# Attention kernel: a pair's first low-key copy placed behind the peak rows

## Chip, cores and metric

The kernel runs on one core of a Trainium2 chip. The metric is device time of one execution in microseconds (us); 1030.94, 1035.48 and 1040.95 us were measured for the kernel before, median 1035.48.

## What is computed

An array of 16 images, 128 channels by 16 x 16 pixels, goes through four layers. The change lies in the attention of the second and the fourth.

```python
x = x + conv3x3(group_norm(x))                        # layer 0
x = x + attention_1(group_norm(x))                    # layer 1: softmax attention, 8 heads of 16, per image
t = tokens(x)
t = t + linear_attention(layer_norm(t))               # layer 2
t = t + experts_top1(layer_norm(t))
t = t + causal_attention(layer_norm(t))               # layer 3, 8 heads of 16
t = t + experts_top2(layer_norm(t))

# inside both softmax attentions
scores = einsum('bhqd,bhkd->bhqk', q, k) * scale      # (causal: + mask)
attn = softmax(scores, axis=-1)
o = einsum('bhqk,bhkd->bhqd', attn, v)
```

## The kernel before

The stages run one after the other: convolution, `attention_stage` with the prefix a1 (layer 1), linear attention, experts, `attention_stage` with the prefix a3 (layer 3, causal), experts, and the combination at the end. The change lies in `attention_stage`, so it acts in a1 and in a3.

**Operands in parts.** The stage goes over 8 pairs of images; a pair q has a first image (p = 0) and a second (p = 1), each of 256 tokens with 8 heads. Queries and keys (o = 0 and o = 1) are each kept as a high part and a low part, so that a product of the two carries more digits. ScalarE writes the high part (`high_part`, L913), VectorE the low part (`low_part`, L764), for both images of a pair at once. SyncE (SP) then copies them inside on-chip memory into `split`, whose buffers have four groups of 16 rows each for queries and for keys: each part of each operand goes to two groups, so it takes two DMAs of 128 KB. That is `spread(q, p)` (L557): eight DMAs for an image, in the order high queries, high keys, low queries, low keys. There are four buffers (`RING`), and `spread` waits at L561 until the buffer's last reader, a `keyed_scores` of two pairs before, has run. From then on a DMA also clears the two peak rows of the buffer (L563).

**Slots.** A slot g is one head of one image; a pair has 16 slots. Every engine runs through the same slots, and `due(g, offset)` tells which pair's step falls in slot g: that of pair q falls in slot 16 q + offset. In a slot TensorE (PE) computes `scores(g)` (L1087) of one head, from all four parts, and `keyed_scores(g - 14)` (L1107) of the head 14 slots back. VectorE takes the largest score of each query (`peaks`, L781). When an image's eight heads are through, PE turns these peaks (`turn_peaks`, L1154, offset 8 or 16), ScalarE writes them negated as a high part (`high_peak`, L923), VectorE the rest as a low part (`low_peak`, L794, offsets 9 and 17), and SP sends each as a row of 8 KB into the same buffer of queries (`send_peaks`, L574), each after waiting for its part (L577). The first `keyed_scores` of an image waits for these two rows (L1100), the first `scores` of an image for all eight copies (L1079). Then come ScalarE's exponentials, the mixing with the values (L1133) and the projection.

**SP's order.** SP is one queue that issues in the order in which its program has the DMAs, and a wait on it holds all that is behind it. In a pair's 16 slots it runs: `send_peaks(q - 1, 1)` of the pair before (offset 17), the first image of the next pair with `spread(q + 1, 0)` (offset -11, slot 5 of the pair in work), `send_peaks(q, 0)` (offset 9), `spread(q + 1, 1)` (offset -3, slot 13). In a3 it also loads answers and expert weights, behind `send_peaks` of second images. The keyed scores of image (q, 0) begin in slot 14 of the pair, the scores of image (q + 1, 0) in slot 16.

Of the kernel before, what the change touches and what calls it, by code (L numbers as in the profile page):

```python
# [7 lines left out]
F32 = mybir.dt.float32  # L8
# [10 lines left out]
PIXELS = SIDE * SIDE  # L19
# [6 lines left out]
HEADS, DH = 8, 16  # L26
# [5 lines left out]
RING = 4  # L32
# [400 lines left out]
def attention_stage(nc, keep, name, weights, causal, router=None, answers=None):  # L433
# [22 lines left out]
    with ExitStack() as ctx:  # L456
        mem = Memory(nc, ctx)

        def sb(label, shape, dtype=F32):
            return mem.sb(f"{name}_{label}", shape, dtype)  # L460
# [4 lines left out]
        def sems(label, n):  # L465
            return mem.sems(f"{name}_{label}", n)
# [19 lines left out]
        parts = [[sb(f"{o}_{h}", [P, PAIR_COLS], F32R) for h in ("high", "low")] for o in "qk"]  # L486
        split = keep.split
# [22 lines left out]
        high_ready, low_ready = sems("high_ready", 2), sems("low_ready", 2)  # L510
        spread_here = [[sems(f"{o}_{h}_here", 2) for h in ("high", "low")] for o in "qk"]
# [20 lines left out]
        def due(slot, offset):  # L532

            q, rest = divmod(slot - offset, SPAN)
            return (q,) if rest == 0 and 0 <= q < PAIRS else ()

        def clears_up_to(image):

            return image // RING + (0 if first else 1)
# [8 lines left out]
        with nc.Block() as block:  # L548
            @block.sync
            def _(sp):  # L550
                def load_answers(q):
                    if q > 0:
                        sp.wait_ge(found_added, q)
                    sp.dma_start(found[:], answers.rearrange("(i p) c -> p i c", p=P)[
                        :, q * PAIR_TILES:(q + 1) * PAIR_TILES, :]).then_inc(found_here, 16)

                def spread(q, p):  # L557

                    buffer = (2 * q + p) % RING
                    if q >= 2:  # L560
                        sp.wait_ge(keyed_ready, (2 * q + p - RING) * HEADS + HEADS)  # L561
                    if clears_up_to(2 * q + p) > 0:
                        sp.dma_start(split[0][PEAK_ROW:PEAK_ROW + 2, buffer, :, :].bitcast(F32),  # L563
                                     keep.zero_row[0:2 * HEADS * IMG_TILES, :]).then_inc(peak_rows_cleared[buffer], 16)
                    for part in range(2):
                        for o in range(2):
                            if p == 0:
                                sp.wait_ge((high_ready, low_ready)[part][o], q + 1)
                            for at in (2 * part + i if o == 0 else part + 2 * i for i in range(2)):
                                sp.dma_start(split[o][at * DH:(at + 1) * DH, buffer, :, :].bitcast(F32),  # L570
                                             parts[o][part][:, p * PIXELS:(p + 1) * PIXELS].bitcast(F32))\
                                    .then_inc(spread_here[o][part][p], 16)

                def send_peaks(q, p):  # L574
                    buffer = (2 * q + p) % RING
                    for row, ready in enumerate((peak_high_ready, peak_low_ready)):
                        sp.wait_ge(ready, 2 * q + p + 1)  # L577
                        sp.dma_start(split[0][PEAK_ROW + row:PEAK_ROW + row + 1, buffer, :, :].bitcast(F32),
                                     peak_parts[:, p, row, :].bitcast(F32)).then_inc(peak_rows[p], 16)

                if answers is not None:
                    load_answers(0)
                if router:
                    router.load(sp)
                if router:
                    router.store_spare(sp)
                for g in slots:
                    for q in due(g, 17):
                        send_peaks(q, 1)
                    if router:  # L590
                        for q in due(g, -46):
                            if q > 0:
                                load_answers(q)
                        for q in due(g, 18):
                            router.load_weights_of(sp, q + 1)
                    for q in due(g, -11):
                        spread(q, 0)
                    for q in due(g, 9):
                        send_peaks(q, 0)
                    for q in due(g, -3):  # L600
                        spread(q, 1)
                if router:
                    router.store_pads(sp, 0)

# [1766 lines left out]
```

## Time and profile before

| What | Value |
|---|---|
| Runs, median of 3 | 1035.48 us (1030.94 to 1040.95) |
| The profiled execution | 1030.51 us, span 1028.6 us |
| Mean granted clock of TensorE | 0.836 |
| PE busy | 723.5 us (70%) |
| VectorE (DVE) busy | 565.6 us (55%) |
| ScalarE (ACT) busy | 475.9 us (46%) |
| GpSimd (POOL) busy | 401.9 us (39%) |
| a1, about | 60 to 280 us of the span |
| a3, about | 580 to 830 us of the span |

The profiled execution lies at the fast end of the runs. Times in the rows count from the start of its span. A line such as L1107 is one of the kernel; in the timeline the number in brackets at the end of a row is the idle time of the engine before it, and what ended that. "SPq" rows are DMAs that SP issues; the time of such a row is that of the issue alone, and "us to landing" is the time from issue to landing.

### The profile page before, as it was taken

The numbers are of one execution on the slowest core, as the hardware profiler recorded it, in microseconds if no ns is written. First come the engines' busy times: TensorE is split into PE (matmuls) and PEld (weight loads), VectorE is DVE, ScalarE is ACT, GpSimd is POOL, SyncE is SP. The second block draws the span as 40 slices with busy tenths as digits, with TensorE's granted clock in tenths as the row PEclk, the third lists the DMA queues.
The fourth block names the chain that finished last, engine by engine and source line by source line (L and its number), as shares of the span: only waits on it lengthen the run. The fifth ranks groups of instructions, "written<-read, shape, count | busy, mean of one in ns | idle before, by whom it ended". The sixth has DMA issues, their size and how long they took to land. (4 is left out here: it accounts for less than half of the span.)

```text
span 1028.6 us, 19969 instructions
## 1 busy us (share of the span) xinstructions
PE 723.5 (70%) x5731; PEld 605.0 (59%) x5732; DVE 565.6 (55%) x1863; ACT 475.9 (46%) x1023; POOL 401.9 (39%) x527
## 2 busy tenths in 40 slices
PE   1335788887847675718993378999999713999933
PEld 0124566665636565517993256787787613999932
DVE  5935666775537677443553254677766350444426
ACT  3611455665623333205661023455555512888824
POOL 3052233441022353333664210114443651888834
PEclk9766889998968778658997568999999855999975
DMA  4039867778016000012213797689895222333217
GB/s 130 0 39 115 90 78 86 89 91 91 4 49 157 11 21 10 21 42 63 73 54 69 92 108 122 109 123 145 130 138 88 70 67 43 96 92 92 82 53 218
DMA packets 111941, 83.59 MB, mean 81 GB/s; under 512 B 23168, under 2 KB 106240, under 8 KB 111872
## 3 DMA queue, kind: packets, MB, share of 16 engines
q1 hardware_dynamic: 103232, 67.72, 42.1%
q0 software_dynamic: 6912, 14.22, 4.4%
q10 hardware_dynamic: 1728, 0.79, 0.3%
q8 instruction: 35, 0.57, 0.3%
q14 instruction: 34, 0.28, 0.1%
HBM read 28.61 MB, written 19.47 MB: 47 GB/s over the span
## 5 line engine op out<-in xcount | busy, mean ns | idle before, releaser
L930 ACT ACTIVATE a_probs<-a_keyed 128x512 f32<-128x512 f32 (+1 forms) x256 | 137.7, 542 | 170.5 <-PE a_keyed L1110 90.8
L1087 PE MATMUL a_score<-k_split,q_split 128*128 128x256 f32 (+1 forms) x512 | 148.1, 363 | 26.9 <-DMA k_split<-a_k_low 23.0
L1107 PE MATMUL a_keyed<-q_split,k_split 128*128 128x256 f32 (+1 forms) x512 | 127.2, 322 | 35.8 <-DMA q_split<-a_peak_parts 35.3
L2104 POOL DMA_INDIRECT m_y_rows<-m_b_y_now,m_b_answer_at x120 | 117.3, 977 | 58.8 <-issue 46.3
L2184 PE MATMUL m_b_h<-m_b_xT,m_b_w_now 128*128 128x128 f32 x960 | 131.5, 282 | 0.6 <-ACT m_b_w_now L2130 0.5
L1087 PEld LDWEIGHTS a_score<-k_split,q_split 128*128 128x128 f32 x512 | 96.0, 210 | 57.4 <-issue 47.0
L2184 PEld LDWEIGHTS m_b_h<-m_b_xT,m_b_w_now 128*128 128x128 f32 x960 | 121.1, 198 | 1.5 <-issue 1.5
L1107 PEld LDWEIGHTS a_keyed<-q_split,k_split 128*128 128x128 f32 x512 | 94.7, 204 | 41.0 <-DMA q_split<-a_peak_parts 37.7
L781 DVE TENSOR_REDUCE a_peak<-a_score 128x2 f32<-128x512 f32 x128 | 86.3, 685 | 52.2 <-PE a_score L1087 52.0
L1745 POOL DMA_INDIRECT m_x_rows<-m_r_rows,m_r_row_to x96 | 95.2, 991 | 44.5 <-issue 25.4
L781 DVE TENSOR_REDUCE a_chunk_peak<-a_score 128x3 f32<-128x384 f32 x128 | 71.0, 554 | 68.8 <-PE a_score L1091 67.7
L2192 PE MATMUL m_b_y<-m_w_down,m_b_hidT 128*128 x640 | 91.1, 276 | 0.3 <-DVE m_b_y_now L2158 0.3
L2142 DVE TENSOR_TENSOR m_b_hidT<-m_b_half,m_b_h 128x256 f32<-128x256 f32 x80 | 33.7, 421 | 87.4 <-ACT m_b_half L2123 87.4
L2192 PEld LDWEIGHTS m_b_y<-m_w_down,m_b_hidT 128*128 128x128 f32 x640 | 80.8, 192 | 0.7 <-issue 0.7
L2130 ACT ACTIVATE m_b_w_now<-m_w_in 128x512 f32 x120 | 75.3, 628 | 8.2 <-issue 3.4
L144 POOL TENSOR_TENSOR a_rstd<-a_moments,minus_half 128x4 f32<-128x4 f32 x24 | 24.6, 1024 | 134.5 <-DVE a_moments L745 134.5
L2176 PE MATMUL m_b_x<-ident,m_b_x_now 128*128 128x128 f32 x120 | 34.1, 284 | 48.2 <-DMA m_b_x_now<-m_x_rows 48.2
L1133 PE MATMUL a_out<-a_probs,a_values 128*32 128x256 f32 (+1 forms) x1024 | 64.7, 372 | 1.3 <-ACT a_probs L930 1.3
L144 POOL TENSOR_TENSOR m_r_rstd<-m_r_moments,minus_half 128x4 f32<-128x4 f32 x16 | 16.5, 1030 | 118.6 <-DVE m_r_moments L1793 68.3
L1091 PE MATMUL a_score<-mask_q,ident_bf 128*128 128x128 bf16 x256 | 61.8, 242 | 0.0
L1110 PE MATMUL a_keyed<-mask_k,ident_bf 128*128 128x128 bf16 x256 | 55.0, 236 | 0.0
L2118 ACT ACTIVATE m_b_xT<-m_b_x 128x128 f32<-128x128 f32 x120 | 32.2, 268 | 42.8 <-PE m_b_x L2176 42.7
(279 smaller groups left out, 1453.1 us busy)
## 6 DMA issues: line engine op xcount, KB each, us to landing
q_split<-a_q_high SPq DMA_DIRECT2D x64, 128.0 KB, 3.8
k_split<-a_k_high SPq DMA_DIRECT2D x64, 128.0 KB, 4.9
q_split<-a_q_low SPq DMA_DIRECT2D x64, 128.0 KB, 5.9
k_split<-a_k_low SPq DMA_DIRECT2D x64, 128.0 KB, 6.8
m_b_x_now<-m_x_rows SPq DMA_DIRECT2D x120, 64.5 KB
m_found<-m_y_rows SPq DMA_DIRECT2D x8, 512.0 KB
xin<-in_x SPq DMA_DIRECT2D x4, 512.0 KB
m_w_in<-in_L_ffn_W SPq DMA_DIRECT2D x1, 2048.0 KB
```

Of the source, the lines that this page charges most:

```text
L781: nc.vector.tensor_reduce(to, score_bank[n % 2][:, 0:width].rearrange("p (q k) -> p q k", q=chunks), AXIS.X, ALU.max).then_inc(peaked, 1)
L930: nc.scalar.activation(probs[:, n % HEADS, 0:width], keyed_bank[n % 2][:, 0:width], ACT.Exp, scale=DH ** -0.5).then_inc(probs_ready, 1)
L1087: last = nc.tensor.matmul(bank[:, start:stop], split[0][:, buffer, h, tile * P:(tile + 1) * P], split[1][:, buffer, h, 0:keys], start=True ...
L1091: last = nc.tensor.matmul(bank[:, stop - P:stop], keep.ident_bf[:], keep.mask_q[:], start=False, stop=True)
L1107: last = nc.tensor.matmul(cols, split[1][:, buffer, h, k * P:(k + 1) * P], split[0][:, buffer, h, after:PIXELS], start=True, stop=not causal)
L1110: last = nc.tensor.matmul(cols[:, 0:P], keep.ident_bf[:], keep.mask_k[:], start=False, stop=True)
L1133: last = nc.tensor.matmul(out_bank[p][j * QUAD:(j + 1) * QUAD, half * PIXELS + after:(half + 1) * PIXELS], values[:, q % 2, p * IMG_TILES ...
L1745: pool.indirect_dma_start(out=self.x_rows, out_offset=bass.IndirectOffsetOnAxis(ap=self.row_to[:, k, j:j + 1], axis=0), in_=self.rows[:, k ...
L2104: pool.indirect_dma_start(out=y_rows, out_offset=bass.IndirectOffsetOnAxis(ap=answer_at[i][:], axis=0), in_=y_now[i][:], in_offset=None)\
L2130: nc.scalar.activation(w_now[i % STAGED][:], staged_source(expert, i), ACT.Copy)\
L2184: last = nc.tensor.matmul(bank_h[i % 2][:, cols], w_now[i % STAGED][:, cols], xT[i][:], start=True, stop=True)
L2192: last = nc.tensor.matmul(bank_y[i % 2][:, 0:P], hidT[i][:, j * P:(j + 1) * P], w_down[:, expert(i), j, :].rearrange("p e c -> p (e c)"), ...
```

## The change

`spread` no longer copies the low keys; it does high queries, high keys and low queries, six DMAs. The two DMAs of the low keys are issued by the new function `spread_part` (which `spread` calls for the other three too). For a second image it is called right behind `spread`, so the order stays as it was. For a first image it is called at offset -7 and no longer at -11: in SP's order that is right behind `send_peaks(q - 1, 0)`, which falls in the same slot.

```diff
-                    for part in range(2):
-                        for o in range(2):
-                            if p == 0:
-                                sp.wait_ge((high_ready, low_ready)[part][o], q + 1)
-                            for at in (2 * part + i if o == 0 else part + 2 * i for i in range(2)):
-                                sp.dma_start(split[o][at * DH:(at + 1) * DH, buffer, :, :].bitcast(F32),
-                                             parts[o][part][:, p * PIXELS:(p + 1) * PIXELS].bitcast(F32))\
-                                    .then_inc(spread_here[o][part][p], 16)
+                    for o, part in ((0, 0), (1, 0), (0, 1)):
+                        spread_part(q, p, o, part)
+
+                def spread_part(q, p, o, part):
+                    buffer = (2 * q + p) % RING
+                    if p == 0:
+                        sp.wait_ge((high_ready, low_ready)[part][o], q + 1)
+                    for at in (2 * part + i if o == 0 else part + 2 * i for i in range(2)):
+                        sp.dma_start(split[o][at * DH:(at + 1) * DH, buffer, :, :].bitcast(F32),
+                                     parts[o][part][:, p * PIXELS:(p + 1) * PIXELS].bitcast(F32))\
+                            .then_inc(spread_here[o][part][p], 16)
...
                     for q in due(g, 9):
                         send_peaks(q, 0)
+                    for q in due(g, -7):
+                        spread_part(q, 0, 1, 1)
                     for q in due(g, -3):
                         spread(q, 1)
+                        spread_part(q, 1, 1, 1)
```

## Rows read from the trace of the kernel before

**Rows 1.** The page, part 1: busy us, share of the span, instructions of each engine.

```profile
PE 723.5 (70%) x5731; PEld 605.0 (59%) x5732; DVE 565.6 (55%) x1863; ACT 475.9 (46%) x1023; POOL 401.9 (39%) x527
```

**Rows 2.** Waits of PE in 60:280, then 580:830: us in total, times, longest.

```profile
PE a_keyed L1107 <- DMA q_split<-a_peak_parts: 24.0, 7, 4.8
...
PE a_keyed L1107 <- DMA q_split<-a_peak_parts: 11.3, 6, 4.8
```

**Rows 3.** Timeline of PE, both stages: start us, us, line, operation, [idle before <-releaser].

```profile
100.69 0.79 PE L1107 MATMUL a_keyed<-q_split,k_split 128*128 128x256 f32 x2 [2.29 <-DMA q_split<-a_peak_parts]
...
102.13 0.63 PE L1087 MATMUL a_score<-k_split,q_split 128*128 128x256 f32 x2
...
125.32 0.80 PE L1107 MATMUL a_keyed<-q_split,k_split 128*128 128x256 f32 x2 [4.80 <-DMA q_split<-a_peak_parts]
...
150.87 0.50 PE L1107 MATMUL a_keyed<-q_split,k_split 128*128 128x256 f32 x2 [3.03 <-DMA q_split<-a_peak_parts]
...
164.10 0.40 PE L1107 MATMUL a_keyed<-q_split,k_split 128*128 128x256 f32 x2
...
201.52 0.51 PE L1107 MATMUL a_keyed<-q_split,k_split 128*128 128x256 f32 x2 [3.13 <-DMA q_split<-a_peak_parts]
...
204.32 0.50 PE L1087 MATMUL a_score<-k_split,q_split 128*128 128x256 f32 x2
...
249.96 0.79 PE L1107 MATMUL a_keyed<-q_split,k_split 128*128 128x256 f32 x2 [4.48 <-DMA q_split<-a_peak_parts]
...
610.00 0.58 PE L1107 MATMUL a_keyed<-q_split,k_split 128*128 128x256 f32 x1 [4.81 <-DMA q_split<-a_peak_parts]
...
637.09 0.58 PE L1107 MATMUL a_keyed<-q_split,k_split 128*128 128x256 f32 x1 [3.46 <-DMA q_split<-a_peak_parts]
...
781.33 0.38 PE L1107 MATMUL a_keyed<-q_split,k_split 128*128 128x256 f32 x1 [1.15 <-DMA q_split<-a_peak_parts]
```

**Rows 4.** Timeline of SP's DMA issues around pair 2 of a1, columns as above.

```profile
138.52 1.23 SPq L570 DMA_DIRECT2D q_split<-a_q_high  x2
...
141.10 1.25 SPq L570 DMA_DIRECT2D q_split<-a_q_low  x2
...
143.68 1.23 SPq L578 DMA_DIRECT2D q_split<-a_peak_parts  x2
...
157.23 1.19 SPq L578 DMA_DIRECT2D q_split<-a_peak_parts  x2
```

**Rows 5.** DMA issues in 137.7:146, then 147.4:158: KB each, us to landing.

```profile
q_split<-a_q_high SPq DMA_DIRECT2D x2, 128.0 KB, 3.5
...
q_split<-a_q_low SPq DMA_DIRECT2D x2, 128.0 KB, 5.7
...
q_split<-a_peak_parts SPq DMA_DIRECT2D x2, 8.0 KB, 6.4
...
q_split<-a_peak_parts SPq DMA_DIRECT2D x2, 8.0 KB, 2.8
```

**Rows 6.** Timeline of DVE in pair 2 of a1.

```profile
143.16 0.28 DVE L794 SCALAR_TENSOR_TENSOR a_peak_parts<-a_out,a_peak_parts 16x128 fp32r<-16x128 f32 x1 [0.33 <-ACT a_peak_parts L923]
...
149.42 0.40 DVE L754 TENSOR_SCALAR a_xh<-a_in,a_moments,a_rstd 128x128 f32<-128x128 f32 x1
```

**Rows 7.** Stretches behind waits: us, busy (instructions) by engine, granted clock, DMA share, GB/s.

```profile
125.32:131.32 6.00, 6.00 (x34) 4.44 (x35) 1.74 (x4) 2.41 (x5) 2.30 (x2) 0.50 1.03 97
150.87:156.87 6.00, 6.00 (x43) 4.38 (x43) 2.29 (x4) 2.08 (x4) 1.63 (x2) 0.72 1.15 114
...
201.52:207.52 6.00, 5.78 (x51) 4.56 (x51) 3.47 (x7) 3.62 (x8) 2.81 (x3) 1.00 1.16 116
...
249.96:255.96 6.00, 6.00 (x39) 4.76 (x39) 1.89 (x3) 1.56 (x3) 0.88 (x1) 0.62 1.07 101
...
637.09:644.09 7.00, 7.00 (x46) 5.57 (x46) 1.87 (x6) 2.05 (x5) 0.97 (x1) 0.54 1.01 120
```

**Rows 8.** Waits of SP's queue in 580:830: us in total, times, longest.

```profile
SPq L578 <- ACT a_peak_parts L923: 29.9, 8, 9.7
```

## The prediction

> **What bounds the kernel now.** I read the views in this order: the page for the shares, the waits of TensorE (PE) in the two attention stages, the timeline of PE around each long wait, then the queue of SyncE (SP) and its landings behind the wait that repeats. The page gives PE 723.5 us busy of 1028.6, more than any other engine [rows 1]. In the two stages that the change touches (a1 from about 60 to 280 us, a3 from about 580 to 830 us) PE is idle for little but one thing: the first `keyed_scores` of an image waits for the peak rows, 24.0 us in 7 waits in a1 and 11.3 us in 6 waits in a3 [rows 2]. In a1 all seven stand at the first image of a pair, one in each of pairs 0 to 6: 2.29 us in pair 0, then 4.80, 3.03, two that share 6.3 us, 3.13 and 4.48 [rows 3]. In a3 pairs 0 and 1 wait 4.81 and 3.46 us; of the 3.0 us that remain, 1.15 stand at a second image (781.33), which the change leaves alone [rows 3]. Between these waits PE goes from one matmul to the next, so time given back at one is time of the stage, and a stage passes it on whole to what follows.
>
> Why the rows are late is seen in SP's queue. In pair 2 of a1 SP issues high queries at 138.52, low queries at 141.10 and the peak rows at 143.68, each as a group of two DMAs; the low keys are the group between the last two, at about 142.4 [rows 4]. Counted from the issue, landing takes 3.5 us, 5.7 us and, for the peak rows, 6.4 us; the peak rows of the second image, with less in front of them, need 2.8 us [rows 5]. So 8 KB take 6.4 us because 1 MB lies ahead in the same queue. Its pace: low queries land at 141.10 + 5.7 = 146.8, high queries at 138.52 + 3.5 = 142.0, which is 4.8 us for two groups of 2 x 128 KB, 2.4 us a group. The low keys, which the next image's `scores` wants only two slots later, hold the peak rows up for 2.4 us.
>
> **The change part by part.** No instruction, byte or wait is added. In pairs 1 to 7 of both stages the two DMAs of the first image's low keys go behind the two DMAs of the peak rows; those of pair 0 and of all second images keep their place.
>
> *The peak rows.* SP comes to them one group earlier, at 142.4. They are not quite there: VectorE starts on the low part at 143.16, as soon as the high part is done, and needs 0.28 us [rows 6]. SP so waits until about 143.2 and 143.4 for the two. They land behind the low queries, 2.4 us before the 150.87 at which PE now goes on, so at about 148.5. The bounds of this term: nothing, if order in the queue did not set the order of landing, and 3.4 us, if the queue's lag fell by another 1.0 us with it. I take 2.4, since landings grow by one such step from group to group.
>
> Sum of the waits: each wait of pairs 1 to 6 in a1 is longer than 2.4 us, so 6 x 2.4 = 14.4; pair 0 there has 2.29 to give, of which 1.4 arrive (next paragraph); a3 gives 2 x 2.4 = 4.8 in pairs 0 and 1, and 3.0 - 1.1 = 1.9 in its short ones. Together 22.5 us.
>
> *The low keys.* They are issued about 2 us later, at 144.4, but the queue still has low queries to move then, so they land one place later, where the peak rows land now (150.87). What waits for them is the next image's first `scores`. From the resumed `keyed_scores` to it PE needs 204.32 - 201.52 = 2.80 us at full clock [rows 3]; 148.5 + 2.8 = 151.3 is half a microsecond after they landed. That is what is late next, and close. In pair 0 of a1 less lies between, 102.13 - 100.69 = 1.44 us [rows 3], so PE cannot pass the low keys' landing at 100.69 there and gains 1.4 us, not 2.29. In the later pairs of a3, where PE does not wait, low keys some 1 to 2 us later still come before their slot.
>
> *Second images and other engines.* The second image's rows are issued from 157.23 on and land 2.8 us later, both by 160.6, while PE asks for them at 164.10 [rows 3 to 5]: a slack of 3.5 us. When PE arrives up to 3.8 us sooner (2.4 and 1.4 by the clock, below), a few tenths of a new wait can appear; I take 1.0 us off for all pairs. VectorE, which reduces the scores, ends what it has at 149.42 + 0.40 [rows 6], before PE needs it again at 151.3.
>
> *The clock.* After some waits PE runs at half its granted clock (1.2 GHz) before it returns to 2.4 GHz. The mean over the 6 us behind the wait is 0.50, 0.72 and 0.62 in three stretches of a1 and 0.54 over 7 us in a3, but 1.00 behind the wait of 3.13 us [rows 7]. With one more like the second (pair 3), the time at half clock is 6.0 + 3.4 + 3.4 + 4.6 + 6.4 = 23.8 us (twice one minus the mean, times the length). Six us at half clock hold 34 PE instructions, at full clock 51 [rows 7]: a third of that time is lost, 7.9 us; were PE exactly half as fast, it would be 11.9. I take 0.4 of it, 9.5 us. The waits that are left, 4.80 - 2.4 = 2.4 us and less, are shorter than the 3.13 us behind which the clock stayed up, so I count all of it as won; the bound below is nothing of it.
>
> [...]
>
> Sum: 22.5 + 9.5 - 1.0 = 31.0 us. The profiled execution took 1030.51 us, which leaves 999.5. It lies 5.0 us under the median of the runs, near their fastest; pauses of 3.03 and 3.13 us that end with and without a slow stretch are a reason why executions differ. I carry 3 of the 5 us and predict 1003.
>
> **The rivals.** *The slow stretches stay.* The waits shrink, but PE still drops to half clock at what is left. For it: a pause of 3.03 us at 150.87 was enough. Against it: 3.13 us at 201.52 was not [rows 3, 7]. The gain is 22.5 - 1.0 = 21.5, and the time 1009 by the profile, 1012 with the 3 us.
>
> *The low keys become the wait.* A gap in the queue behind the peak rows makes them land, say, 1.5 us later than I think. With a margin of 0.5 us that costs 1.0 us at each of some ten waits: 1013 us. For it: the small margin. Against it: low keys issued at 144.4 need 3.5 us if nothing is ahead [rows 5], so they are at hand at 147.9, before the peak rows have landed.
>
> *The change doesn't do what it says.* The 6.4 us are the lag of any DMA, not the queue ahead; the waits stay and the time is that of before, 1030 to 1035. Against it stand the 2.8 us of the same rows at a second image [rows 5]. The Trainium skill, DMA: Bandwidth & Descriptors, section Specifications, states a fabric ceiling of 435 GB/s; by it a group of 256 KB is worth an estimated 0.6 us, nine such waits give 5.4 us, and the kernel stays within 1%. The trace has 2.4 us a group, so this gets little.
>
> *Slower.* SP now waits for the peaks before it issues low keys. If the peaks of a first image came late, the low keys would come after PE's need. The point: two DMAs into an empty queue need 3.5 us, and 1.2 more for the second; `scores` wants them at 150.87 + 2.80 = 153.7, so an issue after 149.0 loses, 4.6 us after the one I expect. SP's longest wait for peaks in a3 is 9.7 us [rows 8]; were it one at a first image, and each of 14 pairs like it, each would lose 5.1 us, 71 us in all, and the time would be near 1100. Against it: in pair 2 that wait comes to about one microsecond.
>
> **How the numbers follow.** The forecast gets 0.62, the slow stretches 0.20, the low keys 0.08, no effect 0.06, slower 0.04. The forecast's own range is 996 to 1010. The whole range, 992 to 1019, takes in the next two cases: its lower end has eight waits shrunk by 3.4 us and the clock's 11.9, 1003 - 8 - 2.4; its upper end both weak cases in part, and all 5 us of the median. A measurement of this kernel can tell about 1% from no change: under 1025 is faster, over 1046 slower. The first three cases are faster, all but 0.02 of them: 0.88. Same 0.08, slower 0.04.
>
> **What would show it.** `keyed_scores`' wait for peak rows should fall from 24.0 to about 8 us in a1 and from 11.3 to under 5 in a3, the longest to about 2.4. The peak rows of first images should land about 5 us after their issue, and PE's clock behind the waits of pairs 1 to 6 should be 1.00. Wrong would be: `scores` waiting for low keys in most pairs, more than tenths of a microsecond at second images, a clock of 0.5 to 0.7 as now behind shorter waits, or SP held for over 2 us at the peaks of first images.

## The result, and the profile after

| | before | after |
|---|---|---|
| Median of the runs shown together | 1038.22 us (4 runs) | 1002.05 us (4 runs, 1000.99 to 1007.25) |
| Ratio to before, 95% interval | | 0.9684 [0.9651, 0.9718] |
| Profiled execution, span | 1030.51, 1028.6 us | 1000.99, 999.1 us |
| Mean granted clock of TensorE | 0.836 | 0.847 |

The page after, part 1, and the row of `keyed_scores` in its part of costliest groups (busy us, mean ns; idle time before it and what ended it):

```profile
PE 716.1 (72%) x5731; PEld 597.8 (60%) x5732; DVE 565.3 (57%) x1863; ACT 475.7 (48%) x1023; POOL 401.9 (40%) x527
...
L1113 PE MATMUL a_keyed<-q_split,k_split 128*128 128x256 f32 (+1 forms) x512 | 123.9, 315 | 14.2 <-DMA q_split<-a_peak_parts 13.6
```

Instructions are as many as before [rows 1]; PE is busy 7.4 us less with them, since more of them ran at the higher clock. Over the whole span the waits for peak rows are 13.6 us; before, the two stages had 24.0 + 11.3 = 35.3 [rows 2]. By stage, from the waits of PE after, first in 60:280, then in 550:810:

```profile
PE a_keyed L1113 <- DMA q_split<-a_peak_parts: 9.6, 7, 2.7
PE a_score L1093 <- DMA k_split<-a_k_low: 7.5, 1, 7.5
...
PE a_score L1093 <- DMA k_split<-a_k_low: 15.1, 1, 15.1
...
PE a_keyed L1113 <- DMA q_split<-a_peak_parts: 4.0, 3, 2.1
```

The answer to [rows 2]: 24.0 became 9.6 in a1, 11.3 became 4.0 in a3. The waits of `scores` for low keys are one in each stage, at its start, which no order of later copies touches. The timeline of PE after, against [rows 3]; pair 0 of a1 comes first, then pairs 1 to 6, the second image of pair 6, and a3:

```profile
98.10 0.63 PE L1113 MATMUL a_keyed<-q_split,k_split 128*128 128x256 f32 x2
...
99.62 0.77 PE L1093 MATMUL a_score<-k_split,q_split 128*128 128x256 f32 x2
...
120.99 0.50 PE L1113 MATMUL a_keyed<-q_split,k_split 128*128 128x256 f32 x2 [2.73 <-DMA q_split<-a_peak_parts]
141.59 0.50 PE L1113 MATMUL a_keyed<-q_split,k_split 128*128 128x256 f32 x2 [0.86 <-DMA q_split<-a_peak_parts]
...
144.40 0.50 PE L1093 MATMUL a_score<-k_split,q_split 128*128 128x256 f32 x2
...
163.01 0.50 PE L1113 MATMUL a_keyed<-q_split,k_split 128*128 128x256 f32 x2 [0.72 <-DMA q_split<-a_peak_parts]
185.30 0.51 PE L1113 MATMUL a_keyed<-q_split,k_split 128*128 128x256 f32 x2 [1.59 <-DMA q_split<-a_peak_parts]
206.76 0.51 PE L1113 MATMUL a_keyed<-q_split,k_split 128*128 128x256 f32 x2 [0.79 <-DMA q_split<-a_peak_parts]
229.19 0.50 PE L1113 MATMUL a_keyed<-q_split,k_split 128*128 128x256 f32 x2 [1.56 <-DMA q_split<-a_peak_parts]
239.73 0.50 PE L1113 MATMUL a_keyed<-q_split,k_split 128*128 128x256 f32 x2 [1.33 <-DMA q_split<-a_peak_parts]
...
587.75 0.58 PE L1113 MATMUL a_keyed<-q_split,k_split 128*128 128x256 f32 x1 [2.06 <-DMA q_split<-a_peak_parts]
611.98 0.39 PE L1113 MATMUL a_keyed<-q_split,k_split 128*128 128x256 f32 x1 [0.75 <-DMA q_split<-a_peak_parts]
```

Pair 0 of a1 no longer waits at all, and the next image's `scores` (99.62, and 144.40 in pair 2) begin with no idle time. The timeline of SP's queue after, in pair 2 of a1, against [rows 4]:

```profile
133.99 1.24 SPq L573 DMA_DIRECT2D q_split<-a_q_low  x2
136.06 1.19 SPq L581 DMA_DIRECT2D q_split<-a_peak_parts  x2
137.29 1.23 SPq L573 DMA_DIRECT2D k_split<-a_k_low  x2
140.41 0.66 SPq L563 DMA_DIRECT2D q_split<-zero_row  x1
```

SP is held between 133.99 + 1.24 = 135.23 and 136.06, 0.8 us, until the peaks are there. Landings of the DMAs issued in 128.9:137.2 (KB each, median us to landing), against [rows 5]:

```profile
q_split<-a_q_low SPq DMA_DIRECT2D x2, 128.0 KB, 5.6
q_split<-a_peak_parts SPq DMA_DIRECT2D x2, 8.0 KB, 4.9
```

Stretches behind the waits after (us, busy and instructions by engine, granted clock, DMA share, GB/s), against [rows 7]: pairs 1 and 2 of a1, the stretch before pair 0's wait in a3, the one behind it, and pair 1 of a3:

```profile
120.99:126.99 6.00, 5.69 (x46) 4.13 (x46) 3.73 (x8) 4.04 (x8) 3.70 (x3) 1.00 1.16 119
141.59:147.59 6.00, 5.78 (x51) 4.55 (x51) 4.59 (x11) 3.71 (x9) 2.80 (x3) 1.00 0.94 121
...
581.00:588.00 7.00, 4.95 (x24) 4.12 (x23) 4.13 (x9) 1.36 (x2) 0.93 (x1) 0.50 0.86 120
587.75:594.75 7.00, 7.00 (x39) 6.45 (x40) 2.60 (x8) 1.64 (x5) 1.27 (x1) 0.57 1.09 106
611.98:618.98 7.00, 7.00 (x72) 6.22 (x72) 3.33 (x11) 3.15 (x8) 1.27 (x1) 1.00 0.97 125
```

The clock is 1.00 behind the waits of all six pairs 1 to 6 of a1 and of pair 1 of a3. Behind pair 0 of a3 it is 0.57, but PE was at half clock before that wait already (0.50 in 581:588).

Where the 29.5 us of the span went is read from three marks: the first matmul of the stage behind a1, the first `scores` of a3, and VectorE's last division in a3. Timeline rows, before:

```profile
301.57 1.09 PE L1451 MATMUL l_bank_x<-ident,l_w_raw 128*128 128x128 f32 x4 [1.95 <-PEq L47]
...
587.05 0.44 PE L1087 MATMUL a_score<-k_split,q_split 128*128 128x128 f32 x1 [15.01 <-DMA k_split<-a_k_low]
...
814.82 0.42 DVE L805 TENSOR_TENSOR a_heads_out<-a_out,a_rden 128x256 f32<-128x256 f32 x1
```

and after:

```profile
281.74 1.09 PE L1457 MATMUL l_bank_x<-ident,l_w_raw 128*128 128x128 f32 x4 [1.95 <-PEq L47]
...
567.57 0.44 PE L1093 MATMUL a_score<-k_split,q_split 128*128 128x128 f32 x1 [15.10 <-DMA k_split<-a_k_low]
...
785.28 0.42 DVE L811 TENSOR_TENSOR a_heads_out<-a_out,a_rden 128x256 f32<-128x256 f32 x1
```

Up to the end of a1 19.8 us are won, from there to a3 0.3 lost (285.48 became 285.83), in a3 10.1 won (227.77 became 217.71), and nothing behind it. The waits explain 14.4 us in a1 and 7.3 in a3, 21.7 together. They leave 8.2 us in the two stages. PE's busy time, in which the waits do not count, fell by nearly as much there: from 181.0 to 176.0 us in a1 and from 205.9 to 202.9 in a3, for as many matmuls, while the granted clock rose from 0.88 to 0.91 and from 0.93 to 0.95. So that part is put down to the clock; the run `fill` below raises the clock without moving a copy.

### The profile page after: what moved, and what is told of

It reads as the page before. It is cut to its first block and busy times, and to the rows that moved or that the text cites. A ratio compares the mean times of both kernels' runs of the same rounds, so it can differ in the third digit from the quotient of the medians.

```text
span 999.1 us, 19969 instructions
## 1 busy us (share of the span) xinstructions
PE 716.1 (72%) x5731; PEld 597.8 (60%) x5732; DVE 565.3 (57%) x1863; ACT 475.7 (48%) x1023; POOL 401.9 (40%) x527
## 5 line engine op out<-in xcount | busy, mean ns | idle before, releaser
L1113 PE MATMUL a_keyed<-q_split,k_split 128*128 128x256 f32 (+1 forms) x512 | 123.9, 315 | 14.2 <-DMA q_split<-a_peak_parts 13.6
L1093 PEld LDWEIGHTS a_score<-k_split,q_split 128*128 128x128 f32 x512 | 93.8, 205 | 56.5 <-issue 45.8
L1113 PEld LDWEIGHTS a_keyed<-q_split,k_split 128*128 128x128 f32 x512 | 91.9, 198 | 19.0 <-DMA q_split<-a_peak_parts 15.6
L144 POOL TENSOR_TENSOR a_rstd<-a_moments,minus_half 128x4 f32<-128x4 f32 x24 | 24.6, 1024 | 135.3 <-DVE a_moments L751 135.3
L1139 PE MATMUL a_out<-a_probs,a_values 128*32 128x256 f32 (+1 forms) x1024 | 62.6, 362 | 1.3 <-ACT a_probs L936 1.3
```

Of the source, the lines that this page charges most:

```text
L1093: last = nc.tensor.matmul(bank[:, start:stop], split[0][:, buffer, h, tile * P:(tile + 1) * P], split[1][:, buffer, h, 0:keys], start=True ...
L1113: last = nc.tensor.matmul(cols, split[1][:, buffer, h, k * P:(k + 1) * P], split[0][:, buffer, h, after:PIXELS], start=True, stop=not causal)
L1139: last = nc.tensor.matmul(out_bank[p][j * QUAD:(j + 1) * QUAD, half * PIXELS + after:(half + 1) * PIXELS], values[:, q % 2, p * IMG_TILES ...
```

## The experiments

All times are medians. The waits in the table are those of PE in a1 and in a3, in us; "keys" are waits of `scores` for low keys apart from that at the start of a stage. In `fill` idle matmuls take up most of the waits for peak rows, so its 1.5 and 4.0 do not say that the rows came earlier. Kernels that were measured together share their runs of the kernel before, whose medians were 1037.73 us (first four), 1035.57 (next four), 1039.08 (two) and 1039.98 (last).

| Run | us | Ratio to before [95%] | Peak rows, a1 / a3 | Keys, a1 / a3 |
|---|---|---|---|---|
| before | 1038.22 | 1 | 24.0 / 11.3 | 0 / 0 |
| after | 1002.05 | 0.9684 [0.9651, 0.9718] | 9.6 / 4.0 | 0 / 0 |
| a1_only | 1019.72 | 0.9818 [0.9770, 0.9867] | 7.8 / 11.8 | 0 / 0 |
| one_behind | 1023.97 | 0.9872 [0.9827, 0.9917] | 15.2 / 7.9 | 0 / 0 |
| low_queries | 1005.07 | 0.9681 [0.9637, 0.9725] | 8.2 / 4.2 | 0 / 0 |
| both_low | 1017.66 | 0.9811 [0.9766, 0.9856] | 4.6 / 1.1 | 4.3 / 4.6 |
| late_keys | 1007.96 | 0.9711 [0.9660, 0.9761] | 9.5 / 4.5 | 0 / 0 |
| second_too | 1003.32 | 0.9664 [0.9614, 0.9714] | 7.6 / 4.2 | 0 / 0 |
| fill | 1024.74 | 0.9877 [0.9824, 0.9930] | 1.5 / 4.0 | 0 / 0 |
| act_peaks | 1048.32 | 1.0104 [1.0069, 1.0140] | 17.8 / 16.7 | 0 / 0 |
| keys_behind_wait | 1036.68 | 0.9988 [0.9959, 1.0018] | 5.3 / 3.5 | 10.1 / 14.5 |
| fill_pair_0 | 1026.09 | 0.9867 [0.9814, 0.9920] | 9.9 / 3.0 | 0 / 0 |
| three_behind | 1005.47 | 0.9673 [0.9641, 0.9706] | 6.1 / 1.1 | 1.9 / 1.8 |

**Does each stage win its own part?** The changed kernel, with a3 in the old order:

```diff
-                    for q in due(g, -7):
+                    for q in due(g, -7 if first else -11):
                         spread_part(q, 0, 1, 1)
```

> The low keys of first images go behind the peak rows in a1 alone; a3 keeps the order of before. Theory (each stage gains by its own shorter queue): a1's 19.8 us of the 29.5 us of span come back, near 1011 by the profile and 1014 by the median; waits for peak rows 9.6 us in a1, 11.3 in a3. Rival (a3 gained because it began at another time, not by its own order): a3's waits fall too, towards 4 us, and the time is near 1003.

The waits of a1 fell (7.8 us) and those of a3 stayed (11.8). The first matmul behind a1 came at 284.09 us, 17.5 earlier than before, while a3 from its first `scores` took 803.68 - 575.16 = 228.52 us, 227.77 before. So a3 does not win by anything that a1 passes on. At 1019.72 us the kernel is slower than expected: the part between the stages, which holds nothing of the change, took 575.16 - 284.09 = 291.07 us here and 285.48 before. In the other kernels it is 287.5 to 289.7, leaving out `fill_pair_0`, which adds matmuls there. Why it varies stays open; it bounds what single profiled executions can tell.

**Is it the bytes ahead?** Half of them moved, then the low queries in place of the low keys:

```diff
# one_behind: one DMA of the low keys stays ahead
-                def spread_part(q, p, o, part):
+                def spread_part(q, p, o, part, copies=range(2)):
...
                         spread(q, 0)
+                        spread_part(q, 0, 1, 1, (0,))
...
-                        spread_part(q, 0, 1, 1)
+                        spread_part(q, 0, 1, 1, (1,))
# low_queries
-                    for o, part in ((0, 0), (1, 0), (0, 1)):
+                    for o, part in ((0, 0), (1, 0), (1, 1) if p == 0 else (0, 1)):
...
-                        spread_part(q, 0, 1, 1)
+                        spread_part(q, 0, 0, 1)
```

> Only one of the two low-key DMAs of a first image goes behind the peak rows. Theory (each 128 KB ahead of the peak rows costs 1.2 us): waits lie halfway, about 16 us in a1 and 7.5 in a3, some slow stretches of TensorE remain, and the time is 1012 to 1017. Rival (what counts is that SP reaches the peak rows sooner, not the bytes ahead): near 1005. Rival (the last transfer ahead decides, whatever its size): 1030 or more.

> In place of the low keys the low queries of first images go behind the peak rows; the low keys keep the place ahead. Theory (bytes in the queue alone count): as the changed kernel, 1002 within 4 us, waits for peak rows 9 to 10 us in a1. Rival (the peak rows, which go into the queries' buffer, wait for transfers into the same buffer, or the keys' copies are the slow ones): over 10 us apart from the changed kernel.

One DMA less ahead of the rows gives waits of 15.2 and 7.9 us, near the middle between 24.0 and 9.6, and 11.3 and 4.0. The time, 1024 us, missed its expectation by 7 us: the wait of pair 1 is still 3.73 us and that of pair 1 in a3 2.67, and behind both, as in [rows 7], PE runs slowly (one_behind):

```profile
123.15:129.15 6.00, 6.00 (x36) 4.29 (x37) 1.75 (x4) 2.48 (x6) 2.31 (x2) 0.59 1.15 113
...
626.53:633.53 7.00, 7.00 (x44) 5.57 (x45) 1.87 (x6) 2.06 (x5) 0.98 (x1) 0.52 1.13 117
```

So here about half the waits did not give back half the clock's part. With the low queries behind the rows the kernel cannot be told from the changed one: 0.9681 against 0.9684. Which operand is moved makes no difference, how much is ahead does. All copies that were moved are DMAs of 128 KB, so no run tells their bytes from their number.

**Can more go behind the rows?** First three DMAs, then all four of the low parts:

```diff
# three_behind: one DMA of the low queries follows too
-                        spread_part(q, p, o, part)
+                        spread_part(q, p, o, part, range(1 if (p, o, part) == (0, 0, 1) else 2))
...
                     for q in due(g, -7):
+                        spread_part(q, 0, 0, 1, (1,))
                         spread_part(q, 0, 1, 1)
# both_low
-                    for o, part in ((0, 0), (1, 0), (0, 1)):
+                    for o, part in ((0, 0), (1, 0), (0, 1))[:2 if p == 0 else 3]:
...
                     for q in due(g, -7):
+                        spread_part(q, 0, 0, 1)
                         spread_part(q, 0, 1, 1)
```

> The changed kernel, with one of the two DMAs of the low queries behind the peak rows as well, so three DMAs and not two. Theory: the waits for peak rows shrink by another half group, 1.2 us, where they are as long (7 us less over both stages), the low keys land 0.5 to 1 us later and still inside their margin of about 1.7 us, so scores waits at most at the first pairs; SP's queue runs dry for about 0.6 us, which costs each pair a few tenths behind it. Time 996 to 1003. Rival (what made four DMAs behind the rows lose was not the size but any hole in the queue): new waits for low queries and low keys in most pairs and 1007 to 1013.

> Low queries and low keys of first images both go behind the peak rows: 512 KB less ahead of them and not 256. Theory: first images' waits for peak rows fall by another 2.4 us, so to almost nothing; the low parts, issued later, land about when scores wants them, which gives part of it back; 996 to 1000. Rival (the low parts become the wait): waits of scores for low parts of over 1 us in most pairs and 1005 or more.

`both_low` missed its expectation by some 20 us; the rival's 1005 or more came. The waits for peak rows are nearly gone, but others have come. SP's queue and, behind it, PE and VectorE in pair 2 (timelines of the three engines):

```profile
135.15 1.26 SPq L573 DMA_DIRECT2D k_split<-a_k_high  x2
139.72 1.20 SPq L581 DMA_DIRECT2D q_split<-a_peak_parts  x2
140.97 1.23 SPq L573 DMA_DIRECT2D q_split<-a_q_low  x2
142.25 1.25 SPq L573 DMA_DIRECT2D k_split<-a_k_low  x2
...
145.41 1.16 PE L1187 MATMUL a_out<-a_wo,a_oT 128*128 128x128 f32 x8 [0.76 <-ACT a_oT L973]
...
155.93 0.75 DVE L777 SCALAR_TENSOR_TENSOR a_q_low<-a_in,a_bias_qk,a_q_high 128x512 fp32r<-128x512 f32 x1 [0.88 <-DMA q_split<-a_q_low]
...
156.73 1.16 PE L1074 MATMUL a_in<-a_wv,a_xnT 128*128 128x128 f32 x8 [0.84 <-DVE a_q_low L777]
```

SP issues nothing from 136.41 to 139.72, 3.3 us, while it waits for the peaks. All that stands behind comes that much later: the low keys, but also the second image's low queries, whose buffer VectorE must have free before it writes the next pair's low part, and PE waits for VectorE. Such waits for `a_q_low` come six times in a1, 6.1 us in all; after the change there were two, 2.4 us. PE's waits for ScalarE's `a_oT`, one of them shown, grew as well, from 3.0 to 6.8 us in a1, and PE is busy 5.7 us longer there at a granted clock of 0.88 for 0.91. `three_behind` shows where it turns: its waits for peak rows are 3.5 and 2.9 us shorter than the changed kernel's, 1.9 and 1.8 us of waits for low keys have come, and the ratio, 0.9673, is the same. Its time lies 2.5 us above its expectation.

**How much margin have the low keys?** The prediction said half a microsecond. Two edits delay them:

```diff
# late_keys
-                    for q in due(g, -7):
-                        spread_part(q, 0, 1, 1)
                     for q in due(g, -3):
+                        spread_part(q, 0, 1, 1)
                         spread(q, 1)
# keys_behind_wait: inside spread, behind the wait for the buffer and the clearing DMA; due(g, -7) is gone
+                    if p == 1 and q > 0:
+                        spread_part(q, 0, 1, 1)
                     for o, part in ((0, 0), (1, 0), (0, 1)):
                         spread_part(q, p, o, part)
...
                         spread(q, 0)
+                        if q == 0:
+                            spread_part(q, 0, 1, 1)
```

> As the changed kernel, but the low keys of a first image are issued only at offset -3, right ahead of the second image's copies: some 3 us later. Theory (the low keys' margin is 1 to 2 us): scores waits for low keys by about 1 us in each of the pairs of a1, and the time is 1008 to 1016. Rival (the margin is wide): 1002 as the changed kernel.

> The low keys of first images are really issued later here: SP first waits for the second image's buffer and clears its peak rows, so in pair 2 they leave at about 141.0 us and not at 137.29. Theory (the changed kernel has a margin of about 1.7 us, not 0.5): two DMAs into a queue that has run empty land about 4.7 us after the issue, at 145.7, and scores asks at 144.4, so scores waits some 1.3 us in each pair of the first attention stage, 8 us there, and up to as much in the second; the peak rows' waits stay as in the changed kernel. Time 1010 to 1018. Rival (the margin was half a microsecond, as predicted): 3.7 - 0.5 = 3.2 us at each of 14 pairs, 45 us, and the time would be near that of before. Third (low keys are not needed as early as that): no waits, 1002.

`late_keys` did not do what was meant. SP knows nothing of slots: it issues in program order and stops only at waits, and no step of SP stands between offsets -7 and -3. The program is the changed kernel's, in its order too, and its 0.9711 shows how far two measurements of one thing lie apart: 0.3% of the time.

`keys_behind_wait` has the delay: SP issues the low keys 5.1 us after the peak rows, and 1.2 us after them in the changed kernel. The second image's copies go back by one group with them. The timelines of SP and PE in pair 2:

```profile
137.91 1.19 SPq L583 DMA_DIRECT2D q_split<-a_peak_parts  x2
142.98 1.23 SPq L575 DMA_DIRECT2D k_split<-a_k_low  x2
...
147.78 0.48 PE L1095 MATMUL a_score<-k_split,q_split 128*128 128x256 f32 x2 [1.55 <-DMA k_split<-a_k_low]
```

`scores` went on 4.8 us after the issue; it had asked 147.78 - 1.55 - 142.98 = 3.25 us after it. In the changed kernel it asks 144.40 - 137.29 = 7.1 us after the issue and waits for nothing. Were the landing as quick there, the margin would be 2.3 us; the low queries and rows ahead take some of it. The price in this pair was near the expected one (1.55 us for 1.3), the sum was not: 1037 us for 1010 to 1018. That is the time which the rival with a margin of half a microsecond gave, but it is not made up in the rival's way, of 3.2 us at each of 14 pairs: the waits are 10.1 us in a1 and 14.5 in a3, at six pairs each, with 3.0 us the longest. In a1 the clock stays at 1.00 behind all six, and PE's waits for `a_oT` grow there from 3.0 to 6.8 us. In a3 the clock is below 1.00 behind three of the six. Stretches of a3 behind waits of 2.47, 2.25 and 1.85 us:

```profile
633.66:640.66 7.00, 7.00 (x53) 6.51 (x55) 2.85 (x8) 2.83 (x7) 1.27 (x1) 0.76 1.16 114
...
691.43:698.43 7.00, 7.00 (x68) 5.88 (x68) 4.07 (x14) 3.45 (x8) 3.30 (x4) 1.00 1.17 111
719.26:726.26 7.00, 7.00 (x53) 6.51 (x55) 3.22 (x12) 2.84 (x7) 3.33 (x4) 0.76 1.17 113
```

So the whole win of the changed order hangs on where two DMAs of 128 KB stand: ahead of the rows they cost it, and behind the next wait of SP, with the second image's copies pushed back too, they cost it as well.

**And second images?** Their low keys put behind their peak rows too:

```diff
                     for q in due(g, 17):
                         send_peaks(q, 1)
+                    for q in due(g, 1):
+                        spread_part(q, 1, 1, 1)
...
                         spread(q, 1)
-                        spread_part(q, 1, 1, 1)
```

> As the changed kernel, and the low keys of second images go behind their peak rows too (offset 1). Theory (second images wait only twice, 1.33 and 1.16 us): 999 to 1002. Rival (it works for any image): 10 us or more off the changed kernel. Rival (low keys late at slot 24): slower than the changed kernel by over 5 us.

The matmul behind a1 came 2.3 us earlier than after the change (279.46 for 281.74), but a ratio of 0.9664 is not to be told from 0.9684.

**What is the clock's share?** The kernel before, with matmuls whose product is overwritten put ahead of the wait, so that PE does not rest:

```diff
+                    if h == 0 and p == 0 and q < (PAIRS - 1 if first else 2):
+                        if n >= 2:
+                            pe.wait_ge(probs_ready, n - 1)
+                        for _ in range(18):
+                            nc.tensor.matmul(keyed_bank[n % 2][:, 0:P], keep.ident[:], keep.ident[:], start=True, stop=True)
                     if h == 0:
                         pe.wait_ge(peak_rows[p], 32 * (q + 1))
```

> The kernel before, with 18 idle matmuls of 128 columns on TensorE ahead of the wait for peak rows of first images that wait long (pairs 0 to 6 of a1, 0 and 1 of a3); they write a bank that is overwritten. They take about 2 us of the pause. Theory (the slow stretches come from the pauses and cost 9.5 us): the clock stays at 1.00 behind the waits of a1, 1021 by the profile, 1025 by the median, though the peak rows land as late as before. Rival (the clock cost nothing, all of the gain is the waits): as before, 1030 to 1038.

No copy is moved in this kernel, and it is 1.2% faster than before. The clock behind the waits of pairs 1 to 6 of a1 is 1.00 (0.72 behind pair 2 in [rows 7]). Pair 2 in the timeline of PE and in a window:

```profile
145.69 4.18 PE L1103 MATMUL a_keyed<-ident 128*128 128x128 f32 x36
...
147.00:153.00 6.00, 6.00 (x60) 5.22 (x59) 2.49 (x6) 1.19 (x2) 0.35 (x1) 1.00 1.01 125
```

The matmul behind a1 came at 297.27 us, 4.3 earlier, and a3 took 808.33 - 584.84 = 223.5 us, 4.3 shorter: 8.6 us with no row any earlier, near the 8.2 that the waits leave over after the change. The two do not cover quite the same. The idle matmuls (18 in the program, x36 in the profile), expected at 2 us, took some 4 in pair 2, where the wait had been 3.03, so part of what the clock gave was paid for them; and they raised the clock at pair 0 too (in a3 it is 1.00 behind the rows, 0.55 before), which the change does not.

The other way, idle matmuls in the changed kernel ahead of the first 14 `scores` of each stage:

```diff
+                    if n < 14:
+                        for _ in range((40 if first else 100) if n == 0 else 6):
+                            nc.tensor.matmul(keyed_bank[n % 2][:, 0:P], keep.ident[:], keep.ident[:], start=True, stop=True)
```

> The changed kernel, with idle matmuls ahead of the first 14 scores of each stage, so that TensorE does not rest before and in pair 0. It asks whether the slow stretches that are left in pair 0 of both stages (granted clock 0.65 and 0.57) hang on peak rows or on pauses before them. Theory (they come from the rests ahead of them): clock near 1.00 behind 98 us and behind 588 us, 3 to 6 us less than the changed kernel, 996 to 999. Rival (these stretches are paced by VectorE, and the clock costs nothing there): within 2 us of the changed kernel, or slower by the time of the idle matmuls, up to 1008.

The clock came (1.00 from 586 to 621 us), but the median is 24 us longer than the changed kernel's, worse than either expectation. The group of the added matmuls in the lines of PE:

```profile
L1082 PE MATMUL a_keyed<-ident 128*128 128x128 f32 x592 | 71.1, 276 | 0.0
```

They were busy for 71.1 us, part of it beside other rows, and PE as a whole 53 us more than after the change (769.2 for 716.1); pauses of that length were not there to fill. There were too many of them, so the run says only that idle matmuls can cost more than the clock gives back; in `fill`, inside waits that stood anyway, they cost less. Whether pair 0's slow stretch costs anything stays open.

**Is it SP's queue or what lies beneath it?** The order of before, but ScalarE issues the peak rows:

```diff
 # sync: send_peaks and its two calls are gone; scalar:
+                def send_peaks(q, p):
+                    buffer = (2 * q + p) % RING
+                    for row, ready in enumerate((peak_high_ready, peak_low_ready)):
+                        act.wait_ge(ready, 2 * q + p + 1)
+                        act.dma_start(split[0][PEAK_ROW + row:PEAK_ROW + row + 1, buffer, :, :].bitcast(F32),
+                                      peak_parts[:, p, row, :].bitcast(F32)).then_inc(peak_rows[p], 16)
```

> The kernel before with its order of copies, but all peak rows are issued by ScalarE and not by SP, one slot place later than SP's. Theory (the peak rows wait for what is ahead in SP's own queue): in another queue they land 2 to 3 us after their issue, first images no longer wait, slow stretches go, and the time is 990 to 998, less than the changed kernel if ScalarE hides the issues. Rival (all queues share the same 16 engines, and so the same backlog): waits as before, 1030. Rival (64 issues of about 0.6 us delay the exponentials): waits of TensorE for probabilities and 1005 or more.

It came out 1% slower, where 4% faster was expected. The timeline of ScalarE's queue at the first image of pair 2, then the landing of these two DMAs (those issued in 144.7:146.2), then the waits of PE in a1:

```profile
144.75 1.36 ACTq L919 DMA_DIRECT2D q_split<-a_peak_parts  x2
```

```profile
q_split<-a_peak_parts ACTq DMA_DIRECT2D x2, 8.0 KB, 6.6
```

```profile
PE a_keyed L1107 <- DMA q_split<-a_peak_parts: 17.8, 8, 6.3
PE a_in L1059 <- ACT a_xnT L896: 9.0, 7, 2.3
```

On a queue of their own, with nothing of SP's ahead in it, the rows of this image still take 6.6 us; what they queue for is shared. The Trainium skill, DMA: Bandwidth & Descriptors, section Issuing engines are not separate DMA queues, says that DMAs of all issuing engines run on the same 16 DMA engines and interleave; this run agrees, since with another issuer the 6.4 us of [rows 5] did not fall. ScalarE pays for the issuing, and PE waits 9.0 us for its `a_xnT` in a1, 2.6 before, while the waits for peak rows fell there from 24.0 to 17.8 us. Most of the loss in the profiled execution, which at 1055.30 us lies 7 us above the median, stands in a3, though. It took 838.89 - 595.97 = 242.92 us for 227.77 before: the waits for peak rows rose from 11.3 to 16.7 us, 8.4 of them in pair 0. There SP, which no longer stops for the peaks, issued the second image's copies from 609.37 us on, beside the rows (from 609.63), and the later row landed 12.3 us after its issue. How much of the loss is ScalarE's issuing and how much SP's running ahead was not separated.

## Why the prediction was right, and where it was not

**Total.** Forecast 1003 us, measured 1002.05; for the profiled execution 31.0 us less, measured 29.5. The terms that make it up were each off by less than 2 us. That the total is within 1 us is luck: 1.5 us too much gain was forecast, and 1.9 us too much was added for the median.

**Waits.** Forecast 22.5 us less 1.0 for second images, so 21.5 us; measured 21.7. In a1 pair 1 went from 4.80 to 2.73, pair 2 from 3.03 to 0.86, pair 4 from 3.13 to 1.59, pair 6 from 4.48 to 1.56, and the two that shared 6.3 to 0.72 and 0.79. That is 13.5 us for the six against 14.4. In a3 4.81 became 2.06 and 3.46 became 0.75, 2.7 each where 2.4 was said. `one_behind` and `low_queries` show that what stands ahead counts, and not which operand it is, as the step argued from the queue's pace of 2.4 us a group; against them and the measured 2.7 us of a wait the rival *the change doesn't do what it says* falls, and with it the estimate of 0.6 us a group.

**Low keys: the step that failed.** The prediction let them land "one place later, where the peak rows land now", half a microsecond before `scores` asks, and took 1.4 us instead of 2.29 for pair 0 of a1. In fact nothing waits for them, nor at pair 0, whose 2.29 us were won whole. The step set the low keys a whole group of 2.4 us behind the peak rows, at 148.5 and 150.87, as if two rows of 8 KB held the queue up like 256 KB. By the step's own pace the low keys come one group behind the low queries whether the rows go first or not: 146.8 + 2.4 = 149.2. So it is after the change. In pair 2 the low queries land at 133.99 + 5.6 = 139.6, the peak rows at 136.06 + 4.9 = 141.0, and the low keys, one group of 2.4 us behind the low queries, at an estimated 142.0: one microsecond behind the rows, and 2.4 before `scores` at 144.40. So the margin is about two microseconds, which `keys_behind_wait` bears out (at most 2.3 us), and the rival *the low keys become the wait* was further away than its half microsecond. Once such a delay came, in `keys_behind_wait`, the time was that of before and not the rival's 1013.

**Second images.** A wait of 1.33 us has come at that of pair 6 in a1; the 1.15 at 781.33 in a3 stayed, as said. Forecast: 1.0 us for all pairs. More than tenths of a microsecond was named as a sign of being wrong; it came at one second image of sixteen, and the sum's 1.0 us nearly covered it.

**Clock.** Forecast 9.5 us; the waits leave 8.2 in the two stages, and `fill` has 8.6. The size was about right. Its ground was weak, though. The prediction said that the waits left would be too short for the clock to fall. Behind 2.73 us it stayed at 1.00 after the change, but behind 1.85 us in `keys_behind_wait` the mean was 0.76, behind 2.25 us 1.00. Shortness did not decide there; all seven stretches (six in a1, pair 1 of a3) are at 1.00 now, and by these rows they need not have been. That the whole term came is in part luck, and what decides the clock behind a pause stays open. The rival *the slow stretches stay* (1012) falls for this kernel on their windows.

**Slower.** SP is held for 0.8 us in pair 2, as forecast. In pair 0 of a1 it waits 2.1 us for the first image's peaks, which was named as a sign of being wrong, but the next `scores` there (99.62) does not wait. The longest wait for peaks in a3, 9.7 us as in [rows 8], still costs nothing. That copies behind a wait of SP can come too late is real: `both_low` and `keys_behind_wait` show it where more stands behind one.

**The 3 us for the median.** The runs after lie 1.1 us above their profiled execution by the median; 3 were carried.

## What to carry to other kernels

A small transfer that the critical engine waits for is priced by the transfers issued ahead of it: read the time between two landings of such transfers, multiply it by the number that can go behind, and move as many as still land before their own reader asks. To find where the moved ones land, do not count the small transfer as a full one. The room for that is bounded by the issuing queue's own waits: what is put behind a wait comes late by all of that wait, and so does everything after it, the next image's copies included. Count the clock's share apart from the wait's, and test it by keeping the engine busy inside the wait, no longer than the wait lasts.

## What was not expected

- The length of a pause did not decide what the clock did: 1.00 behind 2.73 us, 1.00 behind 2.25 us, 0.76 behind 1.85 us.
- Rows of 8 KB on another engine's queue were as late in pair 2 (6.6 us) as on the busy one (6.4 us).
- Issuing them cost ScalarE 1.36 us for two DMAs in pair 2, and the kernel came out 1% slower.
